# One-hots spread over more chunks, a shared bias folded into the experts' bias rows, and a last normalization on two engines

### What is the reference?

```python
shared = new_gelu(xf @ Wfc_s + bfc_s) @ Wproj_s + bproj_s
probs = softmax(xf @ Wr)
topk_p, topk_i = top_k(probs, 2)
topk_p = topk_p / sum(topk_p, -1)          # the two gates of a token add to 1
routed = 0
for e in range(8):
    h = new_gelu(xf @ Wfc[e] + bfc[e]) @ Wproj[e] + bproj[e]
    routed = routed + h * gate[:, e:e + 1]
out = layernorm(x + shared + routed)
```

### Which lines change?

- The shared output bias is no longer added by a matmul (`ones2` times `bpj`) at the start of each shared projection. One VectorE operation adds it to all eight rows of the experts' output biases, the sums go to DRAM (`BOTH`), and the routed blocks load their bias rows from there.
- `one_hots` runs one set after each of more chunks, and PE's parts of the slot map and ScalarE's row numbers move with it; the map is evacuated at chunk 7 of block 3 and turned into addresses at chunk 0 of block 4.
- In block 1, PE projects chunk 0 after `fc` of chunk 3, not of chunk 2.
- The last batch's normalization is half on VectorE and half on ScalarE.

```diff
@@ attention: shared network on batch 0
-                    if j == 0:
-                        mm(out, ones2[:, :], bpj[SHW][:, :], start=t % 2 == 0, stop=False, skip_group_check=True)
                     for p, (hs, w) in enumerate(((e_hh, 1), (e_hl, 0), (e_hh, 0))):
-                        last_i = mm(out, hs[j % 4][:, cols], wpj1[w][:, j, :], start=False, ...
+                        last_i = mm(out, hs[j % 4][:, cols], wpj1[w][:, j, :], start=j == 0 and p == 0 and t % 2 == 0, ...
@@ experts: SyncE
+            sp.dma_start(gated_bias[0:NE, 0, :], a["bproj"][0:NE, 0, :]).then_inc(ld_ob, 16)
+            sp.dma_start(gated_bias[0:NE, 1, :], a["bproj"][NE][0:1, :].to_broadcast([NE, D])).then_inc(ld_ob, 16)
...
+                    sp.wait_ge(ob_rd, 1)
+                    sp.dma_start(BOTH, gated_bias[0:NE, 0, :]).then_inc(ob_st, 16)
             sp.wait_ge(own_rd, 1)
+            sp.wait_ge(ob_st, 16)
...
-                sp.dma_start(bias_b[i][:, :], a["bproj"][bass.ds(e, 1)][:, 0:1, :].rearrange("e p n -> (e p) n").to_broadcast([P, D])
+                sp.dma_start(bias_b[i][:, :], BOTH[bass.ds(e, 1)].to_broadcast([P, D])
...
-                sp.wait_ge(last_rd, half.stop)
+                sp.wait_ge(last_rd[h], TT // 2)
@@ experts: ScalarE
-            dispatch = {**{(2 + (g + 5) // KH, (g + 5) % KH): lambda g=g: row_numbers(g) for g in range(KH)}, (3, 5): slot_map_out}
+            dispatch = {(2, 6): lambda: row_numbers(0), (2, 7): lambda: row_numbers(1),
+                        **{(3, g - 1): lambda g=g: row_numbers(g) for g in range(2, 5)}, **{(3, g): lambda g=g: row_numbers(g) for g in range(5, KH - 1)},
+                        (3, KH - 1): lambda: (row_numbers(KH - 1), slot_map_out())}
...
+            act.wait_ge(st_rd, [kind for kind, rows_ in PIECES].count("rstd"))
+            for t in range(B * TT - TT // 2, B * TT):
+                nc.scalar.activation(acc[:, t, :], acc[:, t, :], ACT.Identity, scale=rs[:, t:t + 1],
+                                     bias=mean[:, t:t + 1]).then_inc(last_rd[1], 1)
@@ experts: VectorE
             def masks():
                 dve.wait_ge(ld_tri, 16)
+                dve.wait_ge(ld_ob, 32)
+                tt(gated_bias[0:NE, 0, :], gated_bias[0:NE, 0, :], gated_bias[0:NE, 1, :], ALU.add).then_inc(ob_rd, 1)
...
-                      (1, 4): counts, ... (2, 0): lambda: one_hots(0), (2, 1): lambda: one_hots(1),
-                      **{(2, j + 2): lambda j=j: one_hots(j) for j in range(2, 6)}, (3, 0): lambda: one_hots(6), (3, 1): lambda: one_hots(7),
-                      (3, 2): owners, (3, 6): slots_of_blocks}
+                      (1, 4): counts, ... (2, 0): lambda: one_hots(0), **{(2, j + 4): lambda j=j: one_hots(j) for j in range(1, 4)},
+                      (3, 0): lambda: one_hots(4), (3, 1): owners, **{(3, j - 3): lambda j=j: one_hots(j) for j in range(5, KH)},
+                      (4, 0): slots_of_blocks}
...
-            for t in range((B - 1) * TT, B * TT):
+            for t in range(at, at + TT // 2):
                 ts(acc[:, t, :], acc[:, t, :], rs[:, t:t + 1], mean[:, t:t + 1],
-                   ALU.mult, ALU.add).then_inc(last_rd, 1)
+                   ALU.mult, ALU.add).then_inc(last_rd[0], 1)
@@ experts: TensorE
-                    if j == 0 and r is None:
-                        mm(o, ones2[:, :], bpj[w][:, :], start=t % 2 == 0, stop=False, skip_group_check=True)
...
-            map_after = {(3, 2): range(5), (3, 3): (5,), (3, 4): (6,), (3, 5): (7,)}
+            map_after = {(3, 2): range(3), (3, 3): (3,), (3, 4): (4,), (3, 6): (5,), (3, 7): (6, 7)}
...
-                    if j >= 2:
+                    if is_int(n) and n == 1 and j == 3:
+                        project(n, i, 0, r, small)
+                    if j >= 2 and not (is_int(n) and n == 1 and j == 2):
                         project(n, i, j - 2, r, small)
```

More of the change, by code:

```diff
@@ L158, in build @@
     RES = nc.dram_tensor("residual_sums", (N + S, D), F32, kind="Internal").ap()
+    BOTH = nc.dram_tensor("output_biases", (NE, D), F32, kind="Internal").ap()
     with ctx:
@@ L172, in build @@
         bfc = [keep(f"bfc{i}", [P, KH], F32) for i in range(2)]
-        bpj_raw = [keep(f"bpj_raw{i}", [BR, D], F32) for i in range(2)]
-        bpj = [keep(f"bpj{i}", [P, D], F32R) for i in range(2)]
+        bo_raw = keep("bo_raw", [BR, D], F32)
         xTh, xTl = [keep(f"xT{p}", [P, KD, T], F32R) for p in "hl"]
@@ L187, in attention @@
     ident, ones2, logits = (shared[k] for k in ("ident", "ones2", "logits"))
-    wstage, wfc1, wpj1, bpj_raw, bpj = (shared[k] for k in ("wstage", "wfc1", "wpj1", "bpj_raw", "bpj"))
+    wstage, wfc1, wpj1, raw_bo = (shared[k] for k in ("wstage", "wfc1", "wpj1", "bo_raw"))
     xTh, xTl, uh, ld_xT = (shared[k] for k in ("xTh", "xTl", "uh", "ld_xT"))
@@ L242, in attention @@
         e_hh, e_hl = ([w[i][:, k, :] for i in range(2) for k in range(KD)] for w in (wg, wv))
-        raw_bv, raw_bo = raw[0:BR, 3584:3584 + E], shared["bpj_raw"][1 - SHW]
+        raw_bv = raw[0:BR, 3584:3584 + E]
         ld_v0, ld_c0, ld_c1, ld_c = sem("norm_consts_loaded"), sem("bias_rows_loaded"), sem("rope_loaded"), sem("consts_loaded")
@@ L269, in attention @@
         res_view = RES[0:N, :].rearrange("(b t p) d -> b p t d", b=B, p=P)
-        CONSTS = 6
+        CONSTS = 5
         def stages(b):
@@ L313, in _ @@
             load(ld_c, (ln2[:, :, :], a["ln2"]), (wr[:, :, :], a["wr"]),
-                 (bfc[SHW][:, :], a["bfc"][NE]), (bpj_raw[SHW][:, :], a["bproj"][NE]))
+                 (bfc[SHW][:, :], a["bfc"][NE]))
             skew = a["ext"][G - 1:G - 1 + (2 * G - 2) * G].rearrange("(j n) -> j n", n=2 * G - 2)[:, 0:G]
@@ L367, in _ @@
         def _(pool):
-            for tile in (bv2, bo2, *bpj):
+            for tile in (bv2, bo2):
                 nc.gpsimd.memset(tile[:, :].bitcast(F32), 0.0).then_inc(zeroed, 1)
@@ L678, in _ @@
             nc.vector.tensor_copy(ones2[:, :], ones_raw[:, :])
-            dve.wait_ge(zeroed, 4)
+            dve.wait_ge(zeroed, 2)
             bias_rows(bv2[0:BR, :], raw_bv)
@@ L690, in _ @@
             dve.wait_ge(ld_c, 16 * CONSTS)
-            bias_rows(bpj[SHW][0:BR, :], bpj_raw[SHW][:, :])
             link(nc.vector.tensor_copy(wr_parts[:, :, 0:NE], wr[:, :, :]))
@@ L724, in fc @@
                     pe.wait_ge(split_s, 6)
-                    pe.wait_ge(tab_rd, 5)
+                    pe.wait_ge(tab_rd, 4)
                 need(pe, h_ev, j - 1)
@@ L738, in proj @@
                     cols = slice(t * P, (t + 1) * P)
-                    if j == 0:
-                        mm(out, ones2[:, :], bpj[SHW][:, :], start=t % 2 == 0, stop=False, skip_group_check=True)
                     for p, (hs, w) in enumerate(((e_hh, 1), (e_hl, 0), (e_hh, 0))):
-                        last_i = mm(out, hs[j % 4][:, cols], wpj1[w][:, j, :], start=False, stop=j == KH - 1 and p == 2,
+                        last_i = mm(out, hs[j % 4][:, cols], wpj1[w][:, j, :], start=j == 0 and p == 0 and t % 2 == 0, stop=j == KH - 1 and p == 2,
                                     skip_group_check=True)
@@ L897, in experts @@
 def experts(nc, a, out, shared):
-    ident, ones2, logits = (shared[k] for k in ("ident", "ones2", "logits"))
-    wstage, wfc1, wpj1, bfc, bpj_raw, bpj = (shared[k] for k in ("wstage", "wfc1", "wpj1", "bfc", "bpj_raw", "bpj"))
+    ident, logits = (shared[k] for k in ("ident", "logits"))
+    wstage, wfc1, wpj1, bfc = (shared[k] for k in ("wstage", "wfc1", "wpj1", "bfc"))
     xTh, xTl, uh, ld_xT = (shared[k] for k in ("xTh", "xTl", "uh", "ld_xT"))
     fc_mm, h_ev, hh_rd, hl_rd, pj_mm, bank = (shared[k] for k in ("fc_mm", "h_ev", "hh_rd", "hl_rd", "pj_mm", "bank"))
-    XHL, X1D, RES = (shared[k] for k in ("XHL", "X1D", "RES"))
+    XHL, X1D, RES, BOTH = (shared[k] for k in ("XHL", "X1D", "RES", "BOTH"))
     with ExitStack() as ctx:
@@ L972, in experts @@
         whi_rd = [sem(f"expert_{n}_hi_ready") for n in ("fc", "pj")]
-        w_rd, bpj_rd = [sem(f"expert_{n}_split") for n in ("fc", "pj")], sem("expert_bias_split")
+        w_rd = [sem(f"expert_{n}_split") for n in ("fc", "pj")]
+        ld_ob, ob_rd, ob_st = sem("output_biases_loaded"), sem("output_biases_added"), sem("output_biases_stored")
         ld_one, ld_one_b, ld_one_x = [sem(f"one_{n}_loaded") for n in ("fc", "pj")], sem("one_biases_loaded"), sem("one_slots_loaded")
@@ L989, in experts @@
         row_no_rd, front_out = sem("own_rows_ready"), sem("front_results_added")
-        last_rd, last_mm = sem("last_row_ready"), sem("last_products")
+        last_rd, last_mm = [sem(f"last_rows_ready{h}") for h in range(2)], sem("last_products")
         block = ctx.enter_context(nc.Block())
@@ L1109, in expert_of_one @@
                 need(sp, one_bias, o)
-                sp.dma_start(bias_one[:, :], a["bproj"][bass.ds(e, 1)][:, 0:1, :].rearrange("e p n -> (e p) n").to_broadcast([P, D])
+                sp.dma_start(bias_one[:, :], BOTH[bass.ds(e, 1)].to_broadcast([P, D])
```

(17 more changed lines are left out.)

### Where does the old version spend its time?

How to read it: one execution, slowest core, us unless ns; L and a number is a source line. 1 busy time by engine, 2 the same in 40 slices (tenths; PEclk the granted TensorE clock), 3 DMA queues, 4 the chain that set the end, 5 groups by cost and what they waited for, 6 DMA issues and landing times.

```text
span 919.5 us, 17307 instructions
## 1 busy us (share of the span) xinstructions
PE 888.2 (97%) x5776; PEld 792.5 (86%) x5776; DVE 685.0 (74%) x1691; ACT 548.8 (60%) x1013; POOL 264.2 (29%) x188
## 2 busy tenths in 40 slices
PE   4999999999999898999999999999999999999995
PEld 3788788788778787999999999999999999999995
DVE  7699889889978599566566575766655579997476
ACT  5546656666636744556555455555555568887475
POOL 1000011001010047246635355452535345442000
PEclk9999999999999999999999999999999999999998
DMA  5142224223226424538656474855686648887723
GB/s 168 52 144 88 79 75 137 74 77 112 75 99 206 160 48 87 122 98 252 151 171 157 131 243 107 234 145 162 161 226 168 168 123 230 224 227 203 235 69 115
DMA packets 70167, 133.41 MB, mean 145 GB/s; under 512 B 14332, under 2 KB 55135, under 8 KB 62816
## 3 DMA queue, kind: packets, MB, share of 16 engines
q1 hardware_dynamic: 49904, 107.72, 35.7%
q0 software_dynamic: 16512, 21.32, 14.0%
q10 hardware_dynamic: 3696, 3.67, 1.2%
HBM read 98.18 MB, written 33.46 MB: 143 GB/s over the span
## 4 chain that ended last, share of the span: by engine, by line
PE 60%; DVE 5%; ACT 0%; issue 0%; DVEq 0%; ACTq 0%
PE bank L1718 26%; PE bank L1793 26%; PE bank L1738 3%; PE bank L1744 3%; PE bank L1778 2%; PE bank L1814 0%; DVE s_acc L1483 0%; DVE s_hl L1627 0%; PE bank L1715 0%; PE bank L1833 0%; DVE s_y L1467 0%; DVE s_until_map L1484 0%; DVE s_until_map L1485 0%; PE bank L1729 0%; DVE s_both L1374 0%
## 5 line engine op out<-in xcount | busy, mean ns | idle before, releaser
L1310 ACT ACTIVATE s_h<-bank,k_bfc 128x512 f32<-128x512 f32 (+1 forms) x216 | 134.5, 623 | 201.2 <-PE bank L1793 186.7
L1627 DVE TENSOR_TENSOR s_hl<-s_h,s_hh 128x512 fp32r<-128x512 f32 (+1 forms) x206 | 125.0, 607 | 139.8 <-ACT s_hh L1314 134.9
L1176 POOL DMA_INDIRECT residual_sums<-s_y,s_dest x64 | 108.7, 1699 | 182.2 <-DVE s_y L1557 168.5
L1314 ACT ACTIVATE s_hh<-s_h 128x512 fp32r<-128x512 f32 (+1 forms) x216 | 122.9, 569 | 9.1
L1793 PE MATMUL bank<-k_uh,s_wfc0h 128*128 128x512 f32 (+1 forms) x384 | 120.2, 361 | 0.0
L1718 PE MATMUL bank<-k_wpj1l,s_hh 128*128 128x256 f32 x384 | 108.9, 283 | 4.0 <-DVE s_hl L1627 4.0
L1718 PE MATMUL bank<-k_wpj1h,s_hl 128*128 128x256 f32 x384 | 108.2, 282 | 0.0
L1718 PE MATMUL bank<-k_wpj1h,s_hh 128*128 128x256 f32 x384 | 108.1, 282 | 0.0
L1718 PE MATMUL bank<-s_wpj0h,s_hh 128*128 128x256 f32 x344 | 96.6, 281 | 0.0
L1718 PE MATMUL bank<-s_wpj0h,s_hl 128*128 128x256 f32 x344 | 96.5, 280 | 0.0
L1718 PE MATMUL bank<-s_wpj0l,s_hh 128*128 128x256 f32 x344 | 96.5, 280 | 0.0
(11 more groups left out here) (348 smaller groups left out, 2246.5 us busy)
## 6 DMA issues: line engine op xcount, KB each, us to landing
k_wstage<-wall SPq DMA_DIRECT2D x42, 1024.0 KB
s_acc<-wall SPq DMA_DIRECT2D x14, 1024.0 KB
s_x_res<-x SPq DMA_DIRECT2D x8, 512.0 KB, 4.8
x_rows<-s_x SPq DMA_DIRECT2D x8, 512.0 KB, 3.4
residual_sums<-s_x SPq DMA_DIRECT2D x8, 512.0 KB, 4.3
x_parts<-s_x1h SPq DMA_DIRECT2D x8, 512.0 KB, 2.7
x_parts<-s_x1l SPq DMA_DIRECT2D x8, 512.0 KB, 3.7
k_uh<-x_parts SPq DMA_DIRECT2D x8, 512.0 KB
```

The lines of the kernel that those rows point to most:

```text
L1176: pool.indirect_dma_start(RES, bass.IndirectOffsetOnAxis(dest[:, at:at + 1].bitcast(U32), 0), y[:, t, :], None, bounds_check=N + S - 1, co ...
L1310: nc.scalar.activation(h[j % 2][:, cols], b[:, cols], ACT.Gelu_apprx_tanh, bias=bfc[w][:, j:j + 1]).then_inc(h_ev, 1)
L1314: nc.scalar.activation(hh[j % RING][:, cols], h[j % 2][:, cols], ACT.Copy).then_inc(hh_rd, 1)
L1627: tt(hl[j % RING][:, cols], h[j % 2][:, cols], hh[j % RING][:, cols].bitcast(F32), ALU.subtract).then_inc(hl_rd, 1)
```

### How fast was the old version?

| | before |
|---|---|
| median of 3 runs | 923.8 us (920.94 to 925.58) |
| the profiled execution's own time | 921.3 us |
| its span | 919.5 us |
| mean granted TensorE clock | 0.995 |
| PE busy | 888.2 us, 97% |
| VectorE (DVE) busy | 685.0 us, 74% |
| ScalarE (ACT) busy | 548.8 us, 60% |
| GpSimd (POOL) busy | 264.2 us, 29% |
| last four normalizations (L1682), DVE | 410 ns each |
| same operation on ACT (L1331), last 14.5 us | 588 ns each |

### What was predicted before the run?

TensorE was taken to bound nearly the whole kernel. Bias matmuls 3.3 us, one-hot spread 4.1 us net and the end 0.5 us summed to 7.9 us, from 923.8 us to 915.9 us, range 911.5 to 920.5.

### Faster or slower?

Change in run time: -0.84%.

The kernel now takes 915.53 us (median of 4 runs, 913.94 to 916.06) against 923.3 us for the kernel before in the same rounds (median of 4): ratio 0.9916, 95% interval 0.9900 to 0.9933, so 7.8 us faster.

A forecast was written before the change was run, and what follows sets the result against it.

The forecast's parts named there:

- Main cause: Block 2: one set of one-hots instead of three ahead of VectorE's sixth subtraction removes wait and clock dip, 5.1 us, net 4.1.
- some 0.35 us each: After the old wait: subtraction plus set (3.19 us) outlast a TensorE chunk, losing about 1 us over three or four chunks.
- The price of the lower clock: Behind the 3.6 us wait in block 2: TensorE's next chunk took 4.35 us at 1.2 GHz, 1.5 us too long.
- The bias matmuls: Shared projections: 32 fewer matmuls at 0.118 us make 3.8 us, not 9.0; little saved in first whole block, so 3.3 us.
- Three chunks ahead: First whole block: running PE three chunks ahead hides a first wait only to meet the next, because of VectorE's routing work.
- The end: Last four normalizations on two engines: VectorE loses two of 0.41 us, ScalarE's two take 0.59 us each; 0.5 us saved.
- The way to a slower kernel: Start of fifth block: late slot map delays gather, TensorE waits about 10 us, clock drops, 927 us; slower given 0.05.

### Why was the prediction right, and where its parts were not?

Predicted were 915.9 us (911.5 to 920.5), measured 915.5 us. The total was right, but by some luck: the spread of the one-hots gave about 0.85 us more than its 4.1 us, and the bias and the end gave about 0.7 us and 0.5 us less than their 3.3 us and 0.5 us.

**The sizes in the traces.** The times of single parts leave an uncertainty of nearly 1 us, but the traces are finer. Counted from the first product of block 1, each program reaches the same hidden product in the routed blocks earlier than the kernel before by an amount that stays within 0.02 us from about 420 to 765 us:

| kernel | first product of block 1, us | product in the routed blocks, us | earlier than before |
|---|---|---|---|
| before | 312.19 | 527.85 | |
| one-hots spread alone | 311.08 | 521.80 | 4.94 us |
| bias folded alone | 310.83 | 525.00 | 1.49 us |
| PE three chunks ahead alone | 310.84 | 526.45 | 0.05 us |
| last normalization shared alone | 311.40 | 527.08 | -0.02 us |
| 28 matmuls in the old wait | 310.82 | 526.04 | 0.44 us |
| after | 311.54 | 520.74 | 6.46 us |

The four parts add up to 6.46 us, as in the kernel after. Then, in the small routed blocks from about 770 to 850 us, the profiled executions of all these kernels fall back against that of the kernel before, by 0.8 to 3.0 us, and in each of them VectorE waits there for transfers of weights, up to 0.6 to 1.2 us at once (0.2 us before). It is largest in two kernels whose routed blocks are as before (2.9 us with PE three chunks ahead alone, 3.0 us with the last normalization shared alone), so it does not come from the change, but it is in every time.

**Main cause: right.** Most of the gain comes from the order of VectorE's work in block 2. With the spread of the one-hots alone the kernel took 917.65 us against 922.38 us (ratio 0.9952). Before, three sets of 2.6 us stood ahead of the subtraction that TensorE's (PE's) sixth projection needed; PE stood idle for 3.6 us and then had a mean granted clock of 0.66 for five microseconds. With one set ahead the subtraction ended 1.47 us before PE came for it and the clock stayed at 1.00. VectorE does the same work: it was busy 4.93 of 5 us in the old wait and is so now. With two sets ahead, in a kernel otherwise like the one after, the wait was 1.04 us, without a lower clock behind it.

**Its size: 4.1 us predicted, 4.4 to 4.7 us measured by the times and 4.9 us in the traces; the step that failed is a loss of "some 0.35 us each" over three or four chunks.** The prediction took off about 1 us because subtraction and set together are longer than a chunk of PE. The rate was right: they take 3.18 us, a chunk of PE 2.82 us. But a rate is a loss only once the lead is used up. The lead was 1.47 us and shrank to 1.10, 0.74 and 0.37 us. A fifth such step would have left less than 0.1 us of it; but PE then worked 1.51 us on the slot map, which brought the lead to 1.59 us, and after that VectorE had a chunk without a set. There was no wait. That lead could have been forecast: the subtraction was to come 5 us earlier, and the wait was only 3.6 us long.

**The price of the lower clock: the forecast 1.5 us came with the spread, but only about 0.5 us of it beside the old order.** When 28 matmuls that nobody reads filled the wait of the old kernel, the clock stayed at 1.00, and the kernel took 922.1 us against 922.09 us. Three chunks took 9.55 us instead of 10.08 us, because PE, no longer slow, waited for VectorE every 3.18 us. In the spread VectorE had a lead: there 3.6 us of wait and about 1.6 us of lower clock (5.88 us before, from the sixth projection to the second hidden product behind it, against 4.23 us) went, and a wait of 0.25 us for the slot map came. So the long idle stretch is shown as the reason of the fall there (fill it, and the clock stays), but its cost is not a term that stands by itself. The Trainium skill's TensorE: Matmul & The Clock Gate, section HAM oscillation, tells of idle gaps after which the clock is back at half rate; the case agrees, with 0.66 on average in the five microseconds behind 3.6 us of idle time.

**The bias matmuls: the price of one was right, 3.3 us predicted for all, 2.5 us measured.** Alone, the 32 matmuls fewer gave 919.85 us (ratio 0.9973, 1.7 to 3.3 us). That they cost their spacing of 0.118 us and not the 281 ns of the record is shown: 9 us lie far outside. The Trainium skill's TensorE: Matmul & The Clock Gate, section Back-to-back issue gap, gives 262 cycles for 256 columns, for a matmul by itself without the weight loads of a stream; at 2.4 GHz one would be 109 ns apart by that, an estimate. Here each matmul has its own weight load, and the measured 118 ns decide. Why not all of 32 x 0.118 = 3.8 us came is shown by the traces. Of the four matmuls in block 1 nothing is left, since PE's wait at the second projection grew from 0.19 to 0.67 us, by just the 0.47 us that four take; the prediction had that loss. Of the four beside the attention part nothing is left either: from the first hidden product of batch 0's shared network to that of block 1 it took 28.56 us with them gone (28.62 us in the kernel after), and 28.57 to 28.59 us in four kernels that have them (28.72 us in the kernel before). The prediction had counted these. The twelve of blocks 2 to 4 gave 1.49 us, and the twelve of the last three blocks 1.14 us, 0.3 us less than their spacing, in the last block. Together that is 2.6 us.

**Three chunks ahead: right.** The prediction said that letting PE project chunk 0 of block 1 one chunk later only moves a wait. It gives nothing by itself (ratio 1.0007, 0.9996 to 1.0018); waits of 1.06 and 0.19 us became one of 1.54 us.

**The end: the term of 0.5 us failed.** It took a shorter last computation (four operations of 0.41 us against two of 0.59 us) for a shorter kernel. The four tiles are normalized in 1.09 instead of 1.38 us, but the first output transfer needs the same two operations of VectorE as before and goes out after 0.77 us either way, the second is issued behind it, and the end comes 4.1 us after the normalization begins in both. Alone this part gave a ratio of 0.9991 (0.9982 to 1.0000); a gain of a few tenths is not excluded by the times, but no row shows where it would be.

**The way to a slower kernel** was a slot map that is finished only at the start of block 4 and makes the first gather late. It did not open: the map's addresses were ready at 388.9 us instead of 389.9 us, since everything ahead of them was some 6 us earlier, and PE waited no more than 0.25 us around the start of block 4.

The ratios of the four parts multiply to 0.9923 (0.9952 x 0.9973 x 1.0007 x 0.9991) against 0.9916 for all: they add up within the intervals, with the spread at some three fifths. By the traces it is 4.9 us of 7.6 us (6.46 us up to the routed blocks and 1.14 us in the last three).

Open: whether the kernel after loses a microsecond in some executions to a fall of the clock in block 1. Its own profile shows none behind a wait of 1.92 us; in the kernel with two sets ahead the same block waited 2.01 us and the clock fell to 0.71 over five microseconds. Its other runs were 1.3 to 2.1 us longer than the profiled one at mean clocks of 0.994 to 0.996 against 0.997, which fits but shows no place; the scatter of the small routed blocks is as large.

### What carries over to other kernels?

When an in-order engine makes what another waits for, count two things: the lead with which its result is ready, and by how much the lead shrinks per step. Only what exceeds the lead is a wait, so deferring work past the first needed result can cost nothing even where that engine is slower per step. Count the steps too: here the lead lasted for four, and other work of the waiting engine renewed it just before the fifth. Price a removed matmul by the distance of starts, and a lower clock by what the chunk would take if the next supplier set the pace. Splitting the last computation helps only if it is what the last transfer waits for. Where the times scatter by as much as a part is worth, compare traces from one instruction to another: here they agree to 0.02 us over some 340 us.

### What did the hardware show beside this?

Filling an idle stretch with matmuls that nobody reads kept the clock at 1.00 (3.5 us of work where 3.6 us of idle time were) and did not make the kernel slower. The lower clock came with a delay: behind the wait of 3.6 us PE started nine matmuls about 0.12 us apart, and only from 361.40 to about 364.8 us at the lower pace, 0.21 us apart at 256 columns and 0.43 us at 512. Nearly equal waits, 1.92 and 2.01 us, at the same place of two programs, were followed in one by a granted clock of 1.00 and in the other by 0.71; the second had also waited longer some 9 us ahead of it, 1.63 against 1.14 us, and which of the two differences mattered is not shown. And the profiled executions of all kernels came to the first product of block 1 between 310.8 and 312.2 us, those with the attention part unchanged among them, so about a microsecond between two traces says nothing by itself.
